# Signs of the kept pairs in two pieces, with the read-out of the pair before between them

**Profiler page.** One profiled execution on the slowest core, in us unless ns is written; L12 is line 12 of the kernel. 1 busy time (PEld: TensorE's weight loads), 2 busy tenths in 40 slices (PEclk: granted clock), 3 DMA queues, 4 the chain that ended last, 5 costly groups with the idle time before them and its releaser, 6 DMA issues.

```text
span 217.9 us, 8220 instructions
## 1 busy us (share of the span) xinstructions
PE 172.2 (79%) x3770; PEld 121.3 (56%) x3770; DVE 175.2 (80%) x325; ACT 174.7 (80%) x127; POOL 33.4 (15%) x32
## 2 busy tenths in 40 slices
PE   0596998979989999999799959853985557679860
PEld 0354665656656567566488636642664445566740
DVE  2668669699897899979959987959897999995843
ACT  2596996996989989899414879999799999968560
POOL 1006765662725000000000000100000000000000
PEclk9999999999999999999999988997699999999996
DMA  6999999999999100000000017499999999998676
GB/s 203 436 378 383 385 367 371 341 392 399 388 344 392 26 3 3 5 3 3 3 3 3 3 59 323 158 304 429 424 435 419 421 431 426 420 433 369 282 334 258
DMA packets 6577, 58.61 MB, mean 269 GB/s; under 512 B 1168, under 2 KB 1168, under 8 KB 2576
## 3 DMA queue, kind: packets, MB, share of 16 engines
q1 hardware_dynamic: 5888, 51.53, 58.8%
q0 software_dynamic: 576, 6.42, 7.8%
q10 hardware_dynamic: 80, 0.15, 0.3%
HBM read 32.41 MB, written 25.69 MB: 267 GB/s over the span
## 4 chain that ended last, share of the span: by engine, by line
PE 27%; ACT 25%; DVE 25%; DMA 18%; issue 3%; SPq 1%; DVEq 0%
PE ps L673 27%; DMA x_all<-in_x_dram 18%; ACT ps L406 9%; ACT signs L299 8%; DVE stats_stage L528 6%; DVE x_all L633 6%; ACT y_kept L382 5%; DVE stats_stage L523 2%; DVE swapped L461 2%; DVE swapped L460 2%; ACT x_all L316 1%; DVE x_all L615 1%; ACT stats_stage L382 1%; ACT y_kept L324 1%; DVE swapped L451 1%
## 5 line engine op out<-in xcount | busy, mean ns | idle before, releaser
L673 PE MATMUL ps<-signs,w_taps 64*64 64x392 bf16 x2592 | 167.4, 332 | 30.4 <-DVE x_all L633 21.7
L673 PEld LDWEIGHTS ps<-signs,w_taps 64*64 64x64 bf16 x2592 | 116.5, 108 | 78.8 <-issue 30.6
L673 PE MATMUL ps<-swapped,w_taps 64*64 64x392 bf16 x1152 | 105.5, 338 | 0.0
L299 ACT ACTIVATE signs<-x_all,neg_total 128x3136 bf16<-128x3136 f32 (+3 forms) x28 | 76.0, 2723 | 16.8 <-PE ps L673 11.8
L673 PEld LDWEIGHTS ps<-swapped,w_taps 64*64 64x64 bf16 x1152 | 62.8, 110 | 0.4 <-issue 0.4
L528 DVE BATCH_NORM_STATS2 stats_stage<-ps 128x6 f32<-128x392 f32 x76 | 37.7, 560 | 6.9 <-PE ps L673 6.6
L406 ACT ACTIVATE ps<-ps,shift,scale 128x784 f32<-128x784 f32 (+1 forms) x30 | 34.9, 1189 | 9.5 <-PE ps L673 8.1
L633 DVE TENSOR_TENSOR x_all<-x_all,ps 128x784 f32<-128x784 f32 (+1 forms) x30 | 36.5, 1242 | 5.3 <-ACT ps L406 4.7
L523 DVE BATCH_NORM_STATS2 stats_stage<-y_kept 128x6 f32<-128x448 f16 x42 | 23.3, 613 | 1.5 <-ACT y_kept L324 1.5
L316 ACT ACTIVATE x_all<-x_all 128x1456 f32<-128x1456 f32 (+2 forms) x15 | 22.7, 1513 | 0.0
L615 DVE TENSOR_TENSOR x_all<-x_all,y_kept 128x1568 f32<-128x1568 f32 x10 | 17.9, 1790 | 5.8 <-ACT y_kept L382 5.7
(11 more groups left out here) (60 smaller groups left out, 65.3 us busy)
## 6 DMA issues: line engine op xcount, KB each, us to landing
x_all<-in_x_dram SPq DMA_DIRECT2D x15, 1568.0 KB, 8.7
out_dram<-x_all SPq DMA_DIRECT2D x12, 1568.0 KB, 10.3
out_dram<-x_all SPq DMA_DIRECT2D x8, 784.0 KB, 4.3
x_all<-in_x_dram POOLq DMA_DIRECT2D x4, 1568.0 KB, 11.8
x_all<-in_x_dram SPq DMA_DIRECT2D x2, 784.0 KB, 5.9
y_kept<-in_L_conv_w_dram ACTq DMA_DIRECT2D x1, 144.0 KB, 2.7
y_kept<-in_L_conv_w_dram SPq DMA_DIRECT2D x1, 144.0 KB, 3.7
params<-in_L_conv_b_dram SPq DMA_DIRECT2D x2, 0.2 KB, 6.2
```

What stands on the lines that cost most here:

```text
L299: return nc.scalar.activation(signs[:, j, first + 1:end + 1, 1:W + 1], x_pair[:, first * W:end * W].rearrange("p (h w) -> p h w", w=W), AC ...
L673: return nc.tensor.matmul(ps[col:col + C, bank, 0:CHUNK], w_taps[row:row + C, tap, :], rows, start=(tap == 0), stop=(tap == TAPS * TAPS - 1))
```

**Timings so far.**

| what | before |
|---|---|
| median of 3 runs | 219.21 us |
| the profiled execution, its own time | 219.68 us |
| its span, first to last instruction | 217.9 us |
| PE busy | 172.2 us (79%) |
| ACT busy | 174.7 us (80%) |
| DVE busy | 175.2 us (80%) |
| one swapped copy of one block (second pass), mean | 0.398 us |
| mean granted TensorE clock | 0.968 |
| chain that ended last | PE 27%, ACT 25%, DVE 25%, DMA 18% |

**Reference program.**

```python
def reference(x, w, b, gamma, beta):
    xa = sign(group_norm(x, groups=32))            # only sign(x - mean of the group)
    wc = clip(w - mean(w, axis=1), -1, 1)
    wq = sign(wc) * mean(abs(wc), axis=(1, 2, 3))  # 64 x 64 x 3 x 3
    y = conv(xa, wq, padding=1) + b
    y = (y - mean(y, (0, 2, 3))) * rsqrt(var(y, (0, 2, 3)) + 1e-5)   # statistics over all images
    return x + relu(y * gamma + beta)
```

**Patch.** The signs of a kept pair are taken in two instructions, rows 0 to 28 and 29 to 55 (`HALF_ROWS` is 28). From pair 3 on the read-out of group 1 of the kept pair before stands between them. DVE makes each swapped block on its own: block 0 after the upper signs and ahead of the statistics of group 0, block 1 after the statistics of group 0. PE waits for block 0 in group 0 and for block 1 in group 1. The second pass keeps its instructions; only the value of one wait follows the new count.

```diff
+            def new_signs_around(k, keep=None):
+                act.wait_ge(neg_total_ready, k + 1)
+                if k >= 2:
+                    act.wait_ge(conv_done, 2 * (k - 1))
+                bias = neg_total[:, k:k + 1]
+                sign_rows(k % 2, x_of(k), bias, 0, HALF_ROWS + 1).then_inc(signs_top, 1)
+                if keep is not None:
+                    keep_conv(keep, 1)
+                sign_rows(k % 2, x_of(k), bias, HALF_ROWS + 1, H).then_inc(signs_ready, 1)
...
-            new_signs(1)
+            new_signs_around(1)
             sum_part(2)
             new_signs(2)
             keep_conv(0, 0)
             sum_part(3)
-            keep_conv(0, 1)
-            new_signs(3)
+            new_signs_around(3, 0)
...
             for i in range(2, KINDS):
-                if i <= KEEPS:
-                    keep_conv(i - 1, 1)
-                new_signs(2 * i + 1)
+                if i < KEEPS:
+                    new_signs_around(2 * i + 1, i - 1)
+                else:
+                    if i == KEEPS:
+                        keep_conv(i - 1, 1)
+                    new_signs(2 * i + 1)
...
+            def swap_half(k, g):
+                if g == 0:
+                    dve.wait_ge(signs_top, k // 2 + 1)
+                else:
+                    dve.wait_ge(signs_ready, k + 1)
+                swap_block(k % 2, g).then_inc((swapped_top, swapped_all)[g], 1)
...
             psum_stats(0, 0)
-            swap_both(1)
+            swap_half(1, 0)
+            swap_half(1, 1)
             sum_rest(2)
...
             total(3)
+            swap_half(3, 0)
             psum_stats(2, 0)
             sum_rest(4)
-            swap_both(3)
+            swap_half(3, 1)
             psum_stats(2, 1)
...
+                if i < KEEPS:
+                    swap_half(k + 1, 0)
                 psum_stats(k, 0)
                 if i < KEEPS:
-                    swap_both(k + 1)
+                    swap_half(k + 1, 1)
                 psum_stats(k, 1)
...
-                            pe.wait_ge(swapped_top, t)
+                            pe.wait_ge(swapped_top, KEEPS + t)
...
-                    elif g == 0 and keeps_conv(k):
-                        pe.wait_ge(swapped_all, k // 2 + 1)
+                    elif keeps_conv(k):
+                        pe.wait_ge((swapped_top, swapped_all)[g], k // 2 + 1)
```

More of the change, by code:

```diff
@@ L156, in binary_conv_block @@
         section_done = sem("section_done")
+        signs_top = sem("signs_top")
         signs_ready = sem("signs_ready")
```

**Effect.** Run time went up by 2.0%.

| | before | after |
|---|---|---|
| median | 220.33 us (218.76 to 223.32, 4 runs) | 223.82 us (222.81 to 224.36, 4 runs) |
| the profiled execution, its own time | 219.68 us | 222.81 us |
| its span | 217.9 us | 221.0 us |
| DVE busy | 175.2 us | 181.2 us |
| second pass begins on PE | 120.59 us | 123.49 us |

The ratio after to before is 1.0205, 95% interval 1.0156 to 1.0253. The kernel is slower, where 1.4% faster was forecast; whether by more or less than 2% is not settled, as the interval holds both. 223.82 us lies outside the range of the forecast.

What follows compares the result with a forecast made beforehand. PE was taken as nearly the bound in the first pass, busy 12 us of every 13. Waits of 6.0 us, less some 2.3 us for late read-outs and about 0.5 us, left 3.2 us: 216.2 us, range 214.3 to 219.3.

Steps and rivals of the forecast that it cites:

- One swapped block was to cost DVE twice 0.4 us: Steady period: DVE copies one block from 71.3, 0.4 us twice as in the second pass, and ends its statistics near 74.1.
- the waits for swapped signs mostly go: First pass, before kept pairs: PE waits 6.4 us in seven waits for swapped copies; all but one of 0.4 us are targeted.
- the first wait, 1.8 us: PE's wait at the earliest pair: mostly goes, but DVE's order and the loads give part of it back.
- 6.0 us: First pass: the waits of PE for swapped signs counted as gain in the sum.
- the delayed read-out causes about no stall in a steady period: Steady period: the read-out ends at 71.8 instead of 70.25 us, just when PE wants those banks at 71.8.
- 0.4 us was forecast: Steady period: PE goes on near 74.8 instead of 75.23 us, saving 0.4 us per period.
- the read-outs of the first two kept pairs come about 1 us late and cost 2.3 us in all: Early pairs: upper signs wait for the sum at 28.2 us, so both read-outs come late; some 2.3 us are deducted.
- The forecast gain of 3.2 us: Whole kernel: 6.0 us of waits, less some 2.3 us for two late read-outs, less about 0.5 us.
- its 0.5 us for thin margins: Deduction from the gain: about 0.5 us for extra instructions and thin margins.
- The second pass: Paced by stores, reloads, ACT and DVE, it is only shifted; its own clock dip may move.
- The other side: Five kept pairs: read-out 1.4 us later stalls PE before group 1 by more than the swap wait saved; 220.5 us.

**Why the prediction was wrong.**

The main cause: the new order on DVE puts the copies of signs beside GpSimd's additions, where the two collide. Seven copies took 0.59 to 1.48 us instead of 0.40, 6.4 us too long together (2.2 us before), and they stand ahead of the statistics that free PE's banks and of the sum that the next pair's signs wait for. Two kinds of runs show it. With the statistics put back ahead of the copies, and all else as changed, the kernel took 0.997 of the time before (0.992 to 1.002) instead of 1.0205. With GpSimd's additions left out of both, the kernel before took 219.04 us and the changed one 218.05 us, 0.990 (0.979 to 1.0005) and 0.991 (0.987 to 0.994) of the kernel before with additions: no loss, to about 1%. So neither the new order nor the additions cost the 2% alone. Leaving the additions out also spares DVE's sums their wait for GpSimd, so it does not by itself single out the stretched copies; their durations in the traces do.

The trace before had the warning, in three of its twelve copies in front of kept pairs. The last of them, and the addition that it ran beside (timelines of DVE and of GpSimd before):

```profile
60.84 0.90 DVE L460 COPY swapped<-signs 64x1856 bf16<-64x1856 bf16 x1
```

```profile
59.85 1.39 POOL L285 TENSOR_TENSOR y_kept<-y_kept,x_all 128x560 f32<-128x560 f32 x1
```

Point by point:

- One swapped block was to cost DVE twice 0.4 us, "as in the second pass": this step failed. It took the duration from the second pass, where GpSimd adds nothing, and the sum had no term for longer copies. The forecast does not mention the warning in the trace before: three of its twelve copies took 1.47, 1.72 and 0.90 us instead of 0.64. In the changed kernel a copy that starts within an addition ends 0.25 or 0.26 us after it.
- That the waits for swapped signs mostly go: right in the main. 6.4 us became 1.4 us. Of the first wait, 1.8 us, 1.0 us stayed, behind a stretched copy. But 6.0 us was not a pool of gain by itself: with the additions left out of the kernel before, these waits were only 3.1 us in all.
- That the delayed read-out causes about no stall in a steady period: wrong. The forecast set the read-out's end against the end of PE's group. But PE starts the next group 3.03 us after the last one began, while a group takes 3.20 us to its end, and the upper signs, with the read-out behind them, are released by that end. Upper signs and read-out need 1.65 + 1.46 us less a little overlap, so at pairs 8 and 10 PE's second group started about 0.4 and 0.3 us late. Before, the kept pair started 0.6 us late by the same measure. So 0.3 us was saved per period (12.47 instead of 12.79 us), where 0.4 us was forecast.
- That the read-outs of the first two kept pairs come about 1 us late and cost 2.3 us in all: right in kind and near in size. PE waited 1.16 us for the first and 0.78 us for the second. A wait of 1.35 us for another read-out, ahead of pair 4, was not foreseen; it was 0.43 us before and 0.71 us in the changed kernel without additions, so about half of it follows from the late sum of pair 4, and that from the stretched copies.
- The forecast gain of 3.2 us: it is not there without the collisions either. With the additions left out, PE's waits for swapped signs fell by 2.7 us (3.1 to 0.4), where the sum had 6.0; those for read-outs rose by 2.1 us (0.4 to 2.5), where it had 2.3; those for statistics rose by 0.7 us (1.5 to 2.2), where it had nothing beyond its 0.5 us for thin margins. All three add to 5.0 us without the change and 5.1 us with it. In these two traces PE also stood still for 2.8 and 1.6 us with no reason shown, which may hide some waits.
- The size of the early loss: without the additions pair 4 began 1.01 us later in the changed kernel than in the one before (40.78 and 39.77 us), with them 2.98 us later (43.94 and 40.96). With the additions but DVE's old order it began at 41.97 us, again 1.01 us later. So by these traces the stretched copies make two thirds of it and the rest of the change, with the late read-out, one third.
- The second pass: right, it was only shifted. The traces differ by 2.9 us at its start and by 3.1 us at the end of the span.
- The other side, a stall by the late read-out at 220.5 us, had the right sign with the wrong cause; with that stall and short copies no loss is left outside the noise.
- A slip without weight: the kernel before at 219.21 us less the sum of 3.2 us gives 216.0 us, and 216.2 us was said.

The Trainium skill, "SBUF — State Buffer", section "Who interferes with whom", has the rule: a copy in DVE's two-port mode and a GpSimd operation need the same pair of ports, and the one that issues first holds it for the whole instruction. By that rule copies behind an addition wait and sums do not, and the trace agrees: copies went from 0.40 to as much as 1.48 us and ended just after the addition, while DVE's sums beside additions stayed at 0.72 us. That these copies run in the two-port mode is inferred; no trace here names a copy's mode.

What stays open: PE stood still with nothing shown to wait for in seven of the eight traces, 0.3 us in the kernel before, 0.6 us in the changed one, 2.8 and 1.6 us in the two without additions, all between 44 and 76 us. Its cause wasn't tried. It may be part of the spread among executions of one kernel (218.76 to 224.42 us in 19 executions of the kernel before). How the loss divides between pair 3 and the later pairs stays open too: with the new order at pairs 5 to 11 alone the ratio was 1.0085 (1.0038 to 1.0132), at pair 3 alone 1.0107 (1.0067 to 1.0147).

**What to carry to other kernels.**

When an instruction is moved, look at what the other engines do at its new place, not only at what it waits for; a duration carries over only from a stretch with the same neighbours. An outlier among otherwise equal durations (1.47 us where 0.64 is the rule) is a question to settle before the sum is made. And where one engine's wait is removed by delaying another release of the same engine, compare with its start-to-start period, not with its end.

**What the runs showed of the hardware.**

- A DVE copy of bf16, 64 x 928, takes 0.40 us alone and up to 1.54 us when it starts within one of GpSimd's additions of 1.4 us. In every such case it ended 0.25 to 0.27 us after the addition did. In the kernels without additions none of the copies was stretched. GpSimd was lengthened less: 1.67 us at most, in the kernel before, where 1.37 is the rule.
- DVE's reductions from SBUF (0.72 us) and statistics from PSUM (1.99 us for four) were not lengthened beside the same additions.
- DVE and GpSimd are coupled twice here: through the buffer whose release by DVE's sum starts the next addition 0.14 us later (35.28 to 35.42 us in the changed kernel), and through the copy that follows. An order of DVE that puts a copy right behind the sum invites the collision where the load is already there. It does not force it: in the kernel before the copies of pair 3 follow the sum too, and at 0.64 us each they were done before the load let the addition start at 34.84 us. Of the seven stretched copies in the changed kernel two stood beside additions that began 0.14 us after a sum, the other five beside additions that had waited for a load or for the addition before.
